# Order of VectorE's sampling steps and Fourier evacuations within a tile of 128 pixels

**Trace summary.** One profiled execution on the slowest core, in us unless ns is written; L12 is line 12 of the kernel. 1 busy time (PEld: TensorE's weight loads), 2 busy tenths in 40 slices (PEclk: granted clock), 3 DMA queues, 4 the chain that ended last, 5 costly groups with the idle time before them and its releaser, 6 DMA issues. The chain is left out here.

```text
span 11335.4 us, 186162 instructions
## 1 busy us (share of the span) xinstructions
PE 8587.8 (76%) x45952; PEld 5143.0 (45%) x45952; DVE 7426.5 (66%) x17383; ACT 4400.9 (39%) x9710; POOL 5279.4 (47%) x6770
## 2 busy tenths in 40 slices
PE   8888888888888888875666667666666766666774
PEld 4544444555555444442344444444444444444331
DVE  7666666776776666655666666666666666665565
ACT  5555555555555555542222222222222222222345
POOL 2222222222222222226777777777777777774000
PEclk9999999999999999986777778777777787777876
DMA  0000000000000000007677666767766776764205
GB/s 15 13 13 13 13 13 13 13 13 7 8 13 13 13 13 13 7 27 223 197 218 215 209 210 208 214 205 216 216 209 205 212 214 201 214 207 124 97 0 181
DMA packets 374890, 1254.21 MB, mean 111 GB/s; under 512 B 70424, under 2 KB 71960, under 8 KB 359448
## 3 DMA queue, kind: packets, MB, share of 16 engines
q0 software_dynamic: 285696, 950.77, 28.8%
q1 hardware_dynamic: 85640, 265.63, 6.2%
q10 hardware_dynamic: 2448, 25.69, 0.6%
HBM read 1055.68 MB, written 186.12 MB: 110 GB/s over the span
## 5 line engine op out<-in xcount | busy, mean ns | idle before, releaser
L268 POOL DMA_INDIRECT sa_got<-scratch_table,sa_idx x3600 | 4076.6, 1132 | 1275.0 <-issue 1106.7
L902 POOL COPY at_kvsel<-at_kv 128x128 f32 x3136 | 1174.7, 375 | 3757.3 <-issue 3361.4
L335 DVE SCALAR_TENSOR_TENSOR sa_got<-sa_got,sa_frac 128x256 f32<-128x256 f32 (+1 forms) x3600 | 1527.8, 478 | 879.4 <-DMA sa_got<-scratch_table,sa_idx 803.7
L503 PE MATMUL sa_p_turn<-sa_ident,sa_smp 128*128 128x128 f32 (+1 forms) x3600 | 777.5, 341 | 1500.1 <-DVE sa_smp L340 1475.9
L646 ACT ACTIVATE sa_samp<-sa_p_turn 128x384 f32<-128x384 f32 (+1 forms) x1200 | 572.1, 485 | 1994.0 <-PE sa_p_turn L503 1991.9
L503 PEld LDWEIGHTS sa_p_turn<-sa_ident,sa_smp 128*128 128x128 f32 (+1 forms) x3600 | 503.5, 174 | 1782.9 <-issue 1779.2
L1210 DVE SCALAR_TENSOR_TENSOR at_oimg<-at_vpad,at_taps,at_oimg (+1 forms) x1584 | 1093.5, 690 | 114.2 <-DVE at_oimg L1198 67.6
L340 DVE SCALAR_TENSOR_TENSOR sa_smp<-sa_got,sa_frac 128x128 f32<-128x128 f32 (+1 forms) x3600 | 1043.1, 343 | 0.0
L1000 PE MATMUL at_bank<-at_vpad,at_diag 128*128 (+1 forms) x2016 | 885.1, 555 | 0.0
L510 PE MATMUL sa_p_conv<-sa_samp,sa_wdcn 128*128 128x512 f32 (+1 forms) x2016 | 856.6, 582 | 17.8 <-ACT sa_samp L646 17.8
L1353 ACT ACTIVATE at_probT<-at_bank 128x512 f32<-128x512 f32 x784 | 468.2, 597 | 981.6 <-PE at_bank L978 975.5
(11 more groups left out here) (226 smaller groups left out, 14417.9 us busy)
## 6 DMA issues: line engine op xcount, KB each, us to landing
scratch_table<-sa_trow SPq DMA_DIRECT2D x416, 256.0 KB
sa_got<-scratch_table,sa_idx POOLq DMA_INDIRECT x3600
at_flat<-in_x SPq DMA_DIRECT2D x16, 1568.0 KB, 10.2
scratch_after<-at_oimg SPq DMA_DIRECT2D x16, 1568.0 KB, 7.2
sa_shared<-scratch_after SPq DMA_DIRECT2D x16, 1568.0 KB, 8.6
sa_xin<-scratch_after SPq DMA_DIRECT2D x64, 392.0 KB, 5.7
scratch_after<-sa_img ACTq DMA_DIRECT2D x16, 1568.0 KB, 7.7
qu_xin<-scratch_after SPq DMA_DIRECT2D x16, 1568.0 KB, 6.5
```

The costliest lines, as they stand in the source:

```text
L268: pool.indirect_dma_start(out=got[rows, slot, k, :], out_offset=None, in_=tables[j][:, :], in_offset=bass.IndirectOffsetOnAxis(ap=idx[rows ...
L335: dve.scalar_tensor_tensor(out=got[rows, slot, k, 0:2 * C], in0=got[rows, slot, k, 2 * C:4 * C], scalar=frac[rows, j, 3 * g + k, t, 0:1], ...
L503: last = pe.transpose(p_turn[(j + t + g) % 2][:, k * TP:k * TP + m], smp[0:m, g, k, :], ident[0:m, 0:m])
L902: copy = pool.tensor_copy(kvsel[:, buf(odd, v), :, k, :], kv[:, bass.ds(src, 1), :, :].rearrange("c o t p -> c (o t) p"))
```

**Timings so far.**

| what | value |
|---|---|
| median time | 11,320.4 us |
| time of the profiled execution | 11,337.03 us |
| its span | 11,335.4 us |
| granted TensorE clock, whole span | 0.853 |
| busy share of the span: TensorE, VectorE, ScalarE, GpSimd | 76%, 66%, 39%, 47% |
| busy from 5300 to 10350 us (sampling): TensorE, VectorE, ScalarE, GpSimd | 3387.21, 3299.45, 1321.36, 3920.83 us of 5050 |
| the same stretch: granted clock, DMA share, GB/s | 0.77, 0.70, 210 |

**Reference program.**

```python
# layer 1: nine sampled images, each weighted and summed over channels
for k in range(9):
    s = _bilinear(x, py[..., k], px[..., k])          # 4 corners, weights from the fractions of py, px
    out = out + jnp.einsum('nchw,oc->nohw', s, wk[:, :, k])
...
# layer 2
xf = jnp.fft.rfft2(x.astype(jnp.float32), axes=(2, 3), norm='ortho')
...  # block-diagonal products, relu, soft shrinkage -> xc
out = jnp.fft.irfft2(xc, s=(H, W), axes=(2, 3), norm='ortho').astype(x.dtype)
return out + bias
```

**Change tried.** VectorE takes a tile as a whole: as each of its three groups lands, the group's three steps along y; then, for all three groups, the nine steps along x. `mixed` is counted once for a group and no longer once for a step. The two evacuations of Fourier groups stand behind the tile.

```diff
@@ -324,22 +324,27 @@
                 assert n[0] == PREP
                 dve.sem_inc(S["prep"], 1)
 
-            def lerp(p, q, j, t, g):
-                n = group(p, t, g)
+            def lerp(p, q, j, t):
+
                 rows = slice(0, rows_in(t))
-                slot, use = ring(q, j, t, g)
-                dve.wait_ge(s_got[slot], 48 * use + 48)
-                dve.wait_ge(S["turned"], at(n - GROUPS + 1))
-                dve.sem_inc(S["issue"], 1)
-                for k in range(3):
-                    dve.scalar_tensor_tensor(out=got[rows, slot, k, 0:2 * C], in0=got[rows, slot, k, 2 * C:4 * C], scalar=frac[rows, j, 3 * g + k, t, 0:1],
-                                             in1=got[rows, slot, k, 0:2 * C], op0=ALU.mult, op1=ALU.add).then_inc(S["mixed"], 1)
-                for k in range(3):
-                    dve.wait_ge(S["mixed"], 3 * n + k + 1)
+                for g in range(GROUPS):
+                    slot, use = ring(q, j, t, g)
+                    dve.wait_ge(s_got[slot], 48 * use + 48)
                     dve.sem_inc(S["issue"], 1)
-                    last = dve.scalar_tensor_tensor(out=smp[rows, g, k, :], in0=got[rows, slot, k, C:2 * C], scalar=frac[rows, j, 3 * g + k, t, 1:2],
-                                                    in1=got[rows, slot, k, 0:C], op0=ALU.mult, op1=ALU.add)
-                last.then_inc(S["lerped"], 1)
+                    for k in range(3):
+                        last = dve.scalar_tensor_tensor(out=got[rows, slot, k, 0:2 * C], in0=got[rows, slot, k, 2 * C:4 * C],
+                                                        scalar=frac[rows, j, 3 * g + k, t, 0:1], in1=got[rows, slot, k, 0:2 * C], op0=ALU.mult, op1=ALU.add)
+                    last.then_inc(S["mixed"], 1)
+                for g in range(GROUPS):
+                    n = group(p, t, g)
+                    slot, use = ring(q, j, t, g)
+                    dve.wait_ge(S["mixed"], n + 1)
+                    dve.wait_ge(S["turned"], at(n - GROUPS + 1))
+                    dve.sem_inc(S["issue"], 1)
+                    for k in range(3):
+                        last = dve.scalar_tensor_tensor(out=smp[rows, g, k, :], in0=got[rows, slot, k, C:2 * C], scalar=frac[rows, j, 3 * g + k, t, 1:2],
+                                                        in1=got[rows, slot, k, 0:C], op0=ALU.mult, op1=ALU.add)
+                    last.then_inc(S["lerped"], 1)
 
             def chunk_stats(i, j, c):
                 dve.wait_ge(S["y"], at(CHUNKS * i + c + 1))
@@ -417,7 +422,7 @@
                 for t in range(TILES):
                     behind = list(folds(t - 1)) if fold else []
                     if tiles:
-                        lerp(p, q, j, t, 0)
+                        lerp(p, q, j, t)
                     if table and t == PREP_SLOT:
                         read_offsets(p + 1)
                     if fold and t == 0:
@@ -427,12 +432,8 @@
                         deviation(f)
                     if fold and t == 2:
                         scale_and_shift(f)
-                    if tiles:
-                        lerp(p, q, j, t, 1)
                     for name, g in behind[0:1]:
                         collect(f, o, name, g)
-                    if tiles:
-                        lerp(p, q, j, t, 2)
                     for name, g in behind[1:2]:
                         collect(f, o, name, g)
                     if tiles and t % CHUNK == 0 and t > 0:
```

**Estimate beforehand.** The prediction took GpSimd's gather issues to pace the sampling stage (4,319 of 5,050 us). Longer VectorE streaming, 2.1 us in about 240 tiles, would be 500 us; some 30%, 150 us, gave 11,470 us, range 11,220 to 11,710 us.

**Outcome.** About level: a run takes 0.45% more time than it did.

The time went from 11,320.4 us to 11,378.2 us: the ratio is 1.0045, with a 95% interval of 1.0031 to 1.006, so the kernel became slower by 0.45%. The profiled execution after has a span of 11,379.8 us, 44.4 us over the one before.

The account below looks back on a forecast made before the run.

Parts of the forecast that it names:

- one priced term: Sampling stage: VectorE streams 2.1 us longer in about 240 tiles, 500 us, of which some 30%, 150 us, was taken.
- GpSimd's issues set the pace of the stage: Sampling stage: GpSimd issues gathers one after another, 1.25 us each, 3,455 times, 4,319 us of the 5,050 us stretch.
- VectorE's stream of steps stretches issues: Gathers: GpSimd is held off while VectorE streams interpolation steps; issues average 1,135 ns, not 0.94 us, 670 us in all.
- the tile's first slots come free later: Ring slots: a tile's first come free 2.5 us later, after 4.7 us of steps instead of 2.1; no separate cost.
- VectorE would wait longer for TensorE behind the tile: Behind the tile: transposes and products (0.87 and 1.89 us, twice over) start later, so VectorE waits longer; no total given.
- The way to end on the other side: Samples no longer behind waiting evacuations, last slot free sooner, 164 us of slot waits gone: about 11,160 us; faster 0.25.

**Why: the direction held, the size was two and a half times too large.**

The kernel became slower as forecast, and inside the range, but by 58 us instead of 150. The forecast's one priced term, issues of gathers that VectorE's longer runs of steps hold up, came to 19 us. What cost time was that the tile's first results came late, which had no price, and a gain from the moved evacuations hid most of it.

**The main cause of the slowdown is that the first group's steps along x stand behind the whole tile's steps along y.** With only those three steps put one place forward, behind the second group's y steps, the kernel took 11,177.8 us instead of 11,378.2 us. How it acts can be read in a tile in which VectorE shrinks a piece of the spectrum, which must pass through TensorE and ScalarE before the next piece (a round). The rows are start us, us, engine, line, operation, tiles (written<-read), shapes, count and, in brackets, idle time and what ended it; this is the kernel after:

```profile
7963.15 0.63 DVE L398 TENSOR_SCALAR sa_shared<-sa_shared 128x896 f32<-128x896 f32 x1 [2.09 <-ACT sa_shared L690]
...
7968.41 3.64 DVE L335 SCALAR_TENSOR_TENSOR sa_got<-sa_got,sa_frac 128x256 f32<-128x256 f32 x9
...
7971.97 2.44 DVE L345 SCALAR_TENSOR_TENSOR sa_smp<-sa_got,sa_frac 128x128 f32<-128x128 f32 x9
7972.78 3.52 POOL L268 DMA_INDIRECT sa_got<-scratch_table,sa_idx  x1 [0.30 <-issue]
...
7973.08 0.87 PE L504 MATMUL sa_p_turn<-sa_ident,sa_smp 128*128 128x128 f32 x3 [4.99 <-DVE sa_smp L345]
...
7973.74 1.70 PE L570 MATMUL sa_p_prod<-sa_hid,sa_blocks 128*128 128x448 f32 x2
...
7975.07 0.41 DVE L291 TENSOR_TENSOR sa_dif_xy<-sa_dif_x 128x256 f32<-128x256 f32 x1
...
7978.79 0.63 ACT L690 ACTIVATE sa_shared<-sa_p_prod,sa_vec 128x448 f32<-128x448 f32 x1
...
7979.45 0.63 DVE L398 TENSOR_SCALAR sa_shared<-sa_shared 128x896 f32<-128x896 f32 x1 [3.97 <-ACT sa_shared L690]
```

VectorE starts a shrinkage at 7963.15, goes on to nine y steps and nine x steps, and TensorE stands idle for 4.99 us until the first three x steps are done. Only then come its transposes, the mixing product (L570) and ScalarE's value (L690), for which VectorE waits 3.97 us. The round takes 7979.45 - 7963.15 = 16.3 us. The same round where only the evacuations were moved and each group kept its own steps:

```profile
7520.40 0.63 DVE L393 TENSOR_SCALAR sa_shared<-sa_shared 128x896 f32<-128x896 f32 x1 [2.09 <-ACT sa_shared L688]
...
7525.66 1.27 DVE L335 SCALAR_TENSOR_TENSOR sa_got<-sa_got,sa_frac 128x256 f32<-128x256 f32 x3
...
7526.85 0.87 DVE L340 SCALAR_TENSOR_TENSOR sa_smp<-sa_got,sa_frac 128x128 f32<-128x128 f32 x3
...
7527.96 0.88 PE L502 MATMUL sa_p_turn<-sa_ident,sa_smp 128*128 128x128 f32 x3 [2.62 <-DVE sa_smp L340]
...
7533.66 0.62 ACT L688 ACTIVATE sa_shared<-sa_p_prod,sa_vec 128x448 f32<-128x448 f32 x1
...
7534.31 0.63 DVE L393 TENSOR_SCALAR sa_shared<-sa_shared 128x896 f32<-128x896 f32 x1 [1.58 <-ACT sa_shared L688]
```

TensorE waits 2.62 us, VectorE 1.58 us, and the round takes 13.9 us. TensorE's first transpose comes 7.56 us behind the start of the shrinkage instead of 9.93 us, and that is the whole difference of 2.4 us.

The two rounds are typical. Over the 45 rounds of each kernel (three in each of 15 images) the mean is 16.2 us after the change, 13.5 us before it, 13.5 us where only the evacuations were moved, and 14.8 us where the first three x steps were put forward. Between the kernel after and the moved evacuations alone that adds up to 124 us, beside the 184 us by which the gathers' stretch is longer. In all tiles, it took 2.1 us before the change and 6.8 us after it, in the mean, from a tile's first y step to the end of its first three x steps.

GpSimd pays for the late x steps in two ways. Against the moved evacuations alone, its waits for ring slots (beyond the 0.305 us that stand before every gather) are 100 us instead of 5 us, and the gathers' issues take 4,095.6 us instead of 4,007.9 us: 96 us and 88 us, which make the 184 us.

**What gave most of it back** is the change's other half. With the evacuation alone moved behind the tile, and the steps by group as before, the kernel took 11,166.8 us, 1.3% less than before: VectorE's waits for products fell from 604 to 202 us. With the steps grouped alone it took 11,404.4 us, 0.8% more. The two do not add up: their sum would be 0.5% less, and together they make 0.45% more. The grouping makes the products late again (545 us of waits), so that the evacuations behind the tile wait after all. Against the kernel before, the 45 rounds cost 123 us and the first period 18 us, and the other tiles gained 97 us: that leaves the 44 us.

Point by point:

- That GpSimd's issues set the pace of the stage, and that the change acts there, held: 43.7 of the 44.4 us of span lie between the first and the last gather.
- That VectorE's stream of steps stretches issues held, and is now more than read from one row: with a gap of 0.2 us after every three steps, the longest issue fell from 6.3 us to 1.7 us in the kernel before.
- The step that failed is the sum's only term: VectorE streams 2.1 us longer in 240 tiles with evacuations, and 30% of that, 150 us, comes out as longer issues. GpSimd's busy time grew by 19 us, and 18 of them lie in the first period, which has no evacuations and was not among the 240 tiles. There it is 0.72 us a tile, about a third of 2.1 us; in the 15 periods with evacuations it is 1 us in all. Issues over 3 us fell from 103 to 70, those over 1.5 us rose from 289 to 356. And a microsecond of hold is not a microsecond of time: with the gaps just named, 495 us of busy time went from the kernel before, and 130 us of its stretch.
- That the tile's first slots come free later was named, as 4.7 us instead of 2.1 us, and had no price. By the mean time from the first y step to the end of the first three x steps it was 6.8 us instead of 2.1 us: the forecast counted the steps alone, and nine y steps must also await all three groups of gathers. GpSimd's waits for slots, beyond 0.305 us each, grew from 73 to 100 us. With the 19 us of longer issues and 3 us less of other idle time, these 28 us are the 44 us; that the plain sum of the waits went from 168 to 165 us only says that fewer gathers waited.
- That VectorE would wait longer for TensorE behind the tile had no size either. For the products of the evacuations it was wrong against the kernel before (604 to 545 us) and right against the same evacuations with the steps by group (202 us). For the values of the spectrum, which ScalarE makes of the mixing products, it was right: 94 to 211 us.
- The way to end on the other side was real: evacuations that no longer stand in front of samples. It was sized at 160 us by the slot waits, and the half of the change that does it alone is worth 1.26%, 143 us. That the sizes agree is in part luck: the waits for slots fell by 87 us, 68 of them beyond the 0.305 us, and the other 69 us are shorter issues. The forecast kept it as an alternative instead of setting it against the cost of the grouping, so that the direction too was not worked out and is partly luck: a gain and a cost that it never weighed against each other left a small loss.

What stays open is how the late x steps' cost divides between TensorE's late start and ring slots that come free late: the kernel with the first x steps forward mends both at once. How much of the 88 us of longer issues would be time if they alone were taken away is open too.

**What to carry to other kernels.**

When two engines pass work to and fro within a tile, the step that hands over should stand as early as its data allows; grouping like steps together delays the first hand-over by the length of the group and by the wait for its last input, however cheap the steps are. Split a change that both regroups and reorders into its halves before judging it: here one half was worth -1.3% and the other +0.8%, and together they gave +0.45%, which neither shows by itself. And a stretched or blocked instruction on the pacing engine may only cover a wait: take it away in an experiment before counting its length as time.

**What the runs showed of the hardware.**

A gather's issue on GpSimd, 0.95 us in the median, lasts until shortly after VectorE's next moment of idleness in many cases: in the timeline of the kernel before, some 180 of the 289 issues over 1.5 us end 0.8 to 0.9 us after a gapless run of VectorE ends. The 3.52 us issue above, of the kernel after, does so as well (7976.30, behind the step that ends at 7975.48). Why the other 110 are long is not shown. A gap of about 0.2 us every three steps was enough to end long issues: the longest fell from 6.3 to 1.7 us, and with the evacuations moved as well the kernel took 10,933.1 us, a ratio of 0.9681 to the kernel before.

The Trainium skill, in "SBUF — State Buffer", section "Who interferes with whom", says that a VectorE instruction with two SBUF inputs contends with a GpSimd instruction that reads SBUF, and that the pair of ports the two share is an exclusive lock. The trace agrees that issues end soon after runs of steps with two inputs from SBUF do; that the ports are the reason is shown by no run here. A hold outlasts single steps by far (5.1 us in the kernel after, where nine x steps take 2.44 us), so in the issues counted above it was a gap in VectorE's work, not the end of one instruction, that let GpSimd in.
